# TensorE instead of GpSimd spreads the maxima for the scales of the weight chunks, and the chunks get four staging buffers

## The chip, the cores and the metric

One core of one Trainium2 chip runs the kernel. The metric is the device time of one execution in microseconds (us); lower is better. TensorE (PE in the profile, with its weight loads as PEld), VectorE (DVE), ScalarE (ACT), GpSimd (POOL) and SyncE (SP, which issues the transfers here) each work through their own instructions in order and wait for each other at semaphores.

## The reference

The kernel computes one decoder layer for 32 batches of 128 tokens, 1024 features wide. Only the first of three phases matters here:

```python
x = x + _L0_attn_ref(_layernorm(x, axis=-1), ...)     # attention, 32 heads of 32
    qkv = x @ attn_qkvw + attn_qkvb                    # [1024, 3072] weights
    scores = einsum('bhqd,bhkd->bhqk', q, k) * scale;  probs = softmax(scores)
    ctx = einsum('bhqk,bhkd->bhqd', probs, v);         return ctx @ attn_ow + attn_ob
x = x + _L0_xattn_ref(ctx_4096, ctx_4096, _layernorm(x))
x = x + _L0_ffn_ref(_layernorm(x), weight, bias)       # int8-quantised matmul
```

## The kernel before, in words

Phase 1 computes attention up to ctx. The float32 QKV weights are held as two float16 parts, HI and LO, so that three float16 products give nearly float32 results. They come in 12 chunks of 256 columns (1 MB each), in the order 8, 9, 0, 4, 1, 5, 10, 11, 2, 6, 3, 7; "chunk n" below is the n-th in this order, c its column block. Columns 8 to 11 are V, 0 to 3 are Q, 4 to 7 are K.

One chunk takes these steps. SP loads it into the staging tile `w_stage`. DVE takes the largest magnitude in each partition (`chunk_max`, L493). POOL finds the largest over all 128 partitions (`partition_all_reduce`, L341). A chain of small POOL instructions makes power-of-two scales (L329 to L361): `w_scaled` is signalled at L344, `scales_done` at the end; a Q chunk has three more instructions than a V chunk, a K chunk five more, and chunk 7, the last V chunk, four of its own. ACT makes the HI part (L403), DVE the LO part (L500), and `w_lo` then lets TensorE use the chunk.

The batches are worked on in 16 groups of two. A group is 12 slots. A slot with s % 3 = 0 is a V slot (matmuls of 512 columns, L676, in two half units around the attention work), the others are QK slots for a quad of four heads (L694, Q before and K after the attention work). A quad j computed in slot s has its scores in slot s+3, the reciprocal of its sums and its normalisation (POOL, L380, "norm" below) in slot s+4, and the transposes of its probabilities (L713) and the product with V (L739) in slot s+5. So TensorE's slot 6 opens with the transposes of quad 0, slot 7 with quad 1, slot 9 with quad 2.

In the first group each slot also does chunk work: chunks 0 and 1 ahead of the slots, 2 and 3 in slot 0, and chunk s+3 in slot s for s = 1 to 8. Later groups run as a loop without it. DVE's slot has the maximum at its start and the LO part at its end; POOL's slot does the chunk first and the norm after it; ACT makes the HI part before the exponentials. Two staging buffers alternate. Slot 1 needs chunk 3, slot 4 chunk 5, slot 6 chunk 7, slot 7 chunk 9 and slot 10 chunk 11.

Of the kernel before, what the change touches and what calls it, by code (L numbers as in the profile page):

```python
# [5 lines left out]
F32 = mybir.dt.float32  # L6
# [78 lines left out]
def phase1(nc, sb, pb, sem, dram, shared):  # L85
# [23 lines left out]
    bmax = sb("bias_max", [P, 2, NC_QKV], F32)  # L109
    wmax = sb("w_max", [P, 2, NC_QKV], F32)  # L110
# [17 lines left out]
    w_in = [sem("w_in0"), sem("w_in1")]  # L128
# [54 lines left out]
    early = 2  # L183
    late = {0: (2, 3), **{s: (s + 3,) for s in range(1, NC_QKV - 3)}}
# [26 lines left out]

    def acc_of(s, n):

        return acc[(5 * (s // 3) + (0, 1, 3)[s % 3] + n) % 2]


    def sp_chunk(sp, n):
        c = order[n]
        if n >= 2:
            sp.wait_ge(w_lo, n - 1)  # L220
            sp.wait_ge(w_hi, n - 1)
        sp.dma_start(stage[:, n % 2, :, :], w_d[:, c * CW:(c + 1) * CW].rearrange("(k p) n -> p k n", p=P)
                     ).then_inc(w_in[n % 2], 16)
# [4 lines left out]
    def sp_slot(sp, g, par, s, first, last):  # L228
# [4 lines left out]
        if first and s == 0:  # L233
            for n in late[0]:
                sp_chunk(sp, n)
        if first:
            for n in late.get(s + 1, ()):
                sp_chunk(sp, n)
# [83 lines left out]
    def gpsimd(po):  # L322
# [10 lines left out]
        def chunk(n):  # L333
# [6 lines left out]
            po.wait_ge(w_absmax, n + 1)  # L340
            g.partition_all_reduce(wmax[:, 1, c:c + 1], wmax[:, 0, c:c + 1], P, ABSMAX).then_inc(w_allmax, 1)  # L341
# [57 lines left out]
    def scalar(ac):  # L399
        def chunk(n):  # L400
            c = order[n]
            ac.wait_ge(w_scaled, n + 1)
            nc.scalar.activation(w[:, HI, :, c * CW:(c + 1) * CW], stage[:, n % 2, :, :], ACT.Copy,  # L403
                                 scale=wsc[:, 0, c:c + 1]).then_inc(w_hi, 1)
# [33 lines left out]
        def slot(g, par, s, first, last, tail=False):  # L438
# [49 lines left out]
    def vector(ve):  # L488
        v = nc.vector
        def chunk_max(n):  # L490
            c = order[n]
            ve.wait_ge(w_in[n % 2], 16 * (n // 2 + 1))
            v.tensor_reduce(wmax[:, 0, c:c + 1], stage[:, n % 2, :, :], AX.XY, ALU.max, apply_absolute_value=True).then_inc(w_absmax, 1)  # L493

        def chunk(n):
# [4 lines left out]
            v.scalar_tensor_tensor(out=w[:, LO, :, c * CW:(c + 1) * CW], in0=stage[:, n % 2, :, :],  # L500
# [152 lines left out]
    def tensor(pe):  # L653
        t = nc.tensor

        def transpose_x(g, kt):
# [8 lines left out]
            ins.then_inc(xT_tr, 1)  # L665

# [37 lines left out]
        def slot(g, par, s, first, last, tail=False):  # L704
            def quad(lag):
                return quad_at(g, s, lag, first, tail)
            if quad(PV_LAG):
                gq, j = quad(PV_LAG)
                for b in range(GB):
# [20 lines left out]
            if quad(PV_LAG):  # L730
# [10 lines left out]
                ins.then_inc(pv_ready, 1)  # L741
            if s >= 4 and not last:
# [4 lines left out]
        pe.wait_ge(shared["consts_ready"], shared["consts_n"])  # L747
        for kt in range(KT):
# [733 lines left out]
```

## Time and profile before

| | us |
|---|---|
| median of 3 runs | 2393.16 (2388.41 to 2396.15) |
| span of the profiled execution | 2392.0 |
| TensorE busy in it | 2014.8 (84%) |
| DVE busy | 1592.2 (67%) |
| ACT busy | 1043.6 (44%) |
| POOL busy | 532.9 (22%) |
| mean granted TensorE clock | 0.954 of 2.4 GHz |

No separate time of the profiled execution is given beside its span; the span is 1.2 us under the median of the timed runs. Busy shares are means over the whole span. In the 40 slices of the page (60 us each) TensorE stands at 1, 4, 3 and 4 tenths in the first four and at 9 tenths in the next eighteen, so the first 240 us differ from the rest.

### The profile page before, as it was taken

To read this page: it belongs to the slowest core of one execution; us is meant where nothing else is said; L and a number is where in the kernel's file an instruction comes from. 1 tells how busy PE (TensorE), PEld (TensorE's weight loads), DVE (VectorE), ACT (ScalarE), POOL (GpSimd) and SP (SyncE) were. 2 spreads that over 40 slices of the span, in tenths; PEclk is the share of its full clock that TensorE was granted. 3 is DMA by queue.
4 is the path that set the end of the run, shared out by engine and by line. 5 is a ranking of instruction groups with operands and counts; after the bars stand their busy time and mean duration, and the time that the engine had idled before them with its cause. 6 is when DMAs were issued, how large, how long until landed. Compare 5 with 4: busy or idle time off the path is not lost.

```text
span 2392.0 us, 47973 instructions
## 1 busy us (share of the span) xinstructions
PE 2014.8 (84%) x15576; PEld 1367.4 (57%) x15576; DVE 1592.2 (67%) x3805; ACT 1043.6 (44%) x2949; POOL 532.9 (22%) x520
## 2 busy tenths in 40 slices
PE   1434999999999999999999998749999999995776
PEld 0223677777777777777777776525545455453332
DVE  3334656656665665666666566557888888885998
ACT  1132455555555555555555555422222222225775
POOL 1122221121222121222211121121111111112776
PEclk9766999999999999999999999859999999997999
DMA  3221223322322323232232324452222232221222
GB/s 104 74 81 57 63 84 98 95 83 85 98 83 82 97 89 91 84 98 82 85 97 84 97 85 137 130 194 90 79 85 99 79 104 80 95 85 49 88 88 97
DMA packets 153838, 218.70 MB, mean 91 GB/s; under 512 B 17952, under 2 KB 99872, under 8 KB 153632
## 3 DMA queue, kind: packets, MB, share of 16 engines
q1 hardware_dynamic: 153632, 216.08, 27.9%
q8 instruction: 114, 1.87, 0.3%
q14 instruction: 92, 0.75, 0.1%
HBM read 146.81 MB, written 69.21 MB: 90 GB/s over the span
## 4 chain that ended last, share of the span: by engine, by line
issue 39%; DVE 23%; PE 19%; POOL 8%; ACT 4%; DMA 4%; SPq 1%; DVEq 1%; POOLq 0%; ACTq 0%
PE acc L694 7%; POOL probs L380 6%; PE acc L676 4%; DMA qk_bounce<-qk_parts 3%; DVE ln_newton L78 3%; PE oproj L1020 2%; DVE ln_newton L77 2%; DVE ln_newton L76 2%; ACT row L922 2%; PE probsT_ps L713 1%; DVE x L943 1%; DVE out_sb L1285 1%; PE trans L1029 1%; DVE out_sb L1281 1%; DVE col_squares L1008 1%
## 5 line engine op out<-in xcount | busy, mean ns | idle before, releaser
L694 PE MATMUL acc<-xnT,qkv_w 128*128 128x256 f16 x6144 | 721.5, 277 | 39.0 <-DVE qkv_w L500 23.8
L694 PEld LDWEIGHTS acc<-xnT,qkv_w 128*128 128x128 f16 x6144 | 608.5, 99 | 120.8 <-issue 17.8
L432 ACT ACTIVATE probs<-scores,neg_max,exp_scale 128x128 f32<-128x128 f32 x1024 | 456.0, 466 | 133.3 <-DVE neg_max L584 133.3
L380 POOL TENSOR_TENSOR probs<-probs,prob_recips 128x512 f32<-128x512 f32 x256 | 265.2, 1057 | 1082.2 <-DVE prob_recips L574 1074.7
L676 PE MATMUL acc<-qkv_w,xnT 128*128 128x512 f16 x1536 | 360.4, 385 | 41.9 <-DVE qkv_w L500 38.5
L1020 PE MATMUL oproj<-wo,ctxT_in 128*128 128x512 f16 x1536 | 358.6, 381 | 18.0 <-DMA ctxT_in<-attn_ctx 9.4
L423 ACT ACTIVATE qk<-acc,qk_bias_scaled,w_scales 128x256 f32<-128x256 f32 x256 | 147.9, 579 | 306.7 <-PE acc L694 268.5
L676 PEld LDWEIGHTS acc<-qkv_w,xnT 128*128 128x128 f16 x1536 | 148.9, 99 | 209.3 <-issue 60.5
L1020 PEld LDWEIGHTS oproj<-wo,ctxT_in 128*128 128x128 f16 x1536 | 148.6, 98 | 197.4 <-issue 30.0
L582 DVE TENSOR_REDUCE score_max<-scores 128x4 f32<-128x512 f32 x256 | 172.6, 674 | 68.8 <-PE scores L727 68.7
L432 ACT ACTIVATION_READ_ACCUMULATOR probs<-scores,neg_max,exp_scale 128x1 f32 x1024 | 217.5, 212 | 0.0
L713 PE MATMUL probsT_ps<-ident,probs 128*128 128x128 f32 x1024 | 140.5, 281 | 60.8 <-POOL probs L380 49.9
L886 POOL TENSOR_TENSOR x_in<-x_in,o_bias 128x1024 f32<-128x1024 f32 x32 | 76.8, 2400 | 470.9 <-DMA x_in<-in_x 470.9
L562 DVE COPY probsT<-probsT_ps 128x512 f32<-128x512 f32 x256 | 164.0, 680 | 24.3 <-PE probsT_ps L713 12.7
L713 PEld LDWEIGHTS probsT_ps<-ident,probs 128*128 128x128 f32 x1024 | 120.4, 144 | 80.6 <-POOL probs L380 56.1
L566 DVE SCALAR_TENSOR_TENSOR ctxT<-pv_ps,ctx_scale,ctxT 128x256 f16<-128x256 f32 x128 | 61.4, 480 | 148.8 <-ACT ctxT L448 148.8
L539 DVE TENSOR_TENSOR xnT<-xT_ps,xnT 128x256 f16<-128x256 f32 x122 | 51.6, 423 | 127.5 <-ACT xnT L414 127.4
L1344 PE MATMUL ffn<-cbT,cxT 128*128 128x512 f16 x512 | 122.1, 383 | 6.8 <-ACT cxT L1219 6.8
L739 PE MATMUL pv_ps<-probsT,v 128*32 128x128 f32 x2048 | 87.4, 285 | 42.3 <-DVE probsT L562 21.9
L620 DVE SCALAR_TENSOR_TENSOR v<-acc,w_scales,v_bias 128x256 f32<-128x256 f32 x128 | 56.0, 479 | 99.1 <-PE acc L676 99.1
L546 DVE CAST qk_parts<-qk 128x256 f16<-128x256 f32 x256 | 73.3, 286 | 68.6 <-DMA qk_bounce<-qk_parts 50.1
L727 PE MATMUL scores<-k_stack,q_stack 96*128 96x128 f16 x1024 | 80.7, 222 | 41.3 <-ACT probs L432 23.1
(135 smaller groups left out, 2412.9 us busy)
## 6 DMA issues: line engine op xcount, KB each, us to landing
qk_bounce<-qk_parts SPq DMA_DIRECT2D x512, 64.0 KB
x_group<-in_x SPq DMA_DIRECT2D x16, 1024.0 KB, 5.4
q_stack<-qk_bounce SPq DMA_DIRECT2D x128, 128.0 KB, 2.4
k_stack<-qk_bounce SPq DMA_DIRECT2D x128, 128.0 KB, 2.4
attn_ctx<-ctxT SPq DMA_DIRECT2D x32, 512.0 KB, 3.2
ctxT_in<-attn_ctx SPq DMA_DIRECT2D x32, 512.0 KB, 5.2
x_in<-in_x SPq DMA_DIRECT2D x32, 512.0 KB, 5.9
c<-in_ctx SPq DMA_DIRECT2D x32, 512.0 KB, 3.3
```

The source lines that it names most:

```text
L380: nc.gpsimd.tensor_tensor(probs[:, j % 2, b, :, :], probs[:, j % 2, b, :, :], rsum[:, j % 2, b, :].rearrange("p (h a) -> p h a", a=1).to_b ...
L423: nc.scalar.activation(qk32[:, n, :], bank[:, 0:GT], ACT.Identity, scale=wsc[:, 5, c:c + 1], bias=bscaled[:, jj:jj + 1]).then_inc(qk_evac, 1)
L432: ins = nc.scalar.activation(probs[:, j % 2, b, h, :], sc_ps[b][:, h, :], ACT.Exp, bias=negm[:, j % 2, b, h:h + 1], scale=escale[:, 0, j / ...
L562: v.tensor_copy(pT[:, b, :, :], pT_ps[b][:, :, :]).then_inc(pT_evac, 1)
L582: v.tensor_reduce(mx[:, j % 2, b, :], sc_ps[b][:, :, :], AX.X, ALU.max).then_inc(max_done, 1)
L676: ins = t.matmul(acc_of(s, 0)[:, :], xT[par][:, xp, kt, b * S:(b + 1) * S], w[:, wp, kt, 2 * H + half * 512:2 * H + (half + 1) * 512], sta ...
L694: ins = t.matmul(acc_of(s, n)[:, 0:GT], w[:, wp, kt, col:col + P], xT[par][:, xp, kt, :], start=(kt == 0 and xp == wp), stop=(kt == KT - 1 ...
L713: ins = t.transpose(pT_ps[b][:, h, :], probs[:, j % 2, b, h, :], ident[:, :])
L727: ins = t.matmul(sc_ps[b][:, h, :], qst[0:STACK, j % 4, h, tok], kst[0:STACK, j % 4, h, tok], start=True, stop=True)
L739: ins = t.matmul(pv_ps[h * HD:(h + 1) * HD, b, :], vv[pq][:, b, head * HD:(head + 1) * HD], pT[:, b, h, :], start=True, stop=True, skip_gr ...
L1020: ins = t.matmul(a_ps[half][:, :], cin[par][:, xp, kt, :], wo[:, wp, kt, half * 512:half * 512 + 512], start=(kt == 0 and xp == wp), stop= ...
L1344: ins = t.matmul(m_ps[par][half][:, :], cxT[par][:, kt, :], cbT[:, kt, half * 512:half * 512 + 512], start=(kt == 0), stop=(kt == KT - 1))
```

## The change

After it, DVE's row maxima of a chunk (one column, 128 partitions) are the stationary operand of a float32 matmul, repeated over 128 columns, with the identity as the moving one (`spread`). The result, in a bank of `probsT_ps`, holds every row maximum in each partition, and DVE reduces it along the free dimension (`chunk_allmax`). The bias maxima are taken the same way, from a new tile of 12 rows. Only the one `partition_all_reduce` near the end of phase 1, for the output weights, stays on POOL. There are four staging buffers: the two of `w_stage`, the V tile of odd groups and the tile `cT`. Chunks 0 to 3 load at the start, chunks 4 and 5 in SP's slot 0, chunk s+5 in slot s. In the first group ACT makes a HI part at the end of its slot, DVE makes the LO part at the start of the next slot (in slot 0: after the two reductions), and TensorE's transposes of probabilities also wait for the last `chunk_allmax`.

```diff
+    brows = sb("bias_rows", [NC_QKV, CW], F32)
...
+    stages = [stage[:, 0, :, :], stage[:, 1, :, :],
+              vv[1][:, :, :].rearrange("p b h -> p (b h)").rearrange("p (k n) -> p k n", k=KT),
+              cT[:, :, :, :, :].bitcast(F32).rearrange("p b r k s -> p (b r k s)").rearrange("p (k n) -> p k n", k=KT)]
+    stage_of = (0, 1, 2, 3, 0, 1, 2, 3, 0, 1, 2, 0)
...
+    ahead = 4
+    loads = {0: (4, 5), **{s: (s + 5,) for s in range(1, NC_QKV - 5)}}
...
+    def spread_ps(n):
+        return pT_ps[n % 2][:, 0, :]
...
+        if use_of[n]:
+            before = max(m for m in range(n) if stage_of[m] == stage_of[n])
+            sp.wait_ge(w_lo, before + 1)
+            sp.wait_ge(w_hi, before + 1)
...
         sp_x(sp, 0)
-        for n in range(early):
+        sp_chunk(sp, 0)
+        sp.dma_start(brows[:, :], b_d.rearrange("(c n) -> c n", c=NC_QKV)).then_inc(b_rows_in, 16)
+        for n in range(1, ahead):
             sp_chunk(sp, n)
...
-            po.wait_ge(w_absmax, n + 1)
-            g.partition_all_reduce(wmax[:, 1, c:c + 1], wmax[:, 0, c:c + 1], P, ABSMAX).then_inc(w_allmax, 1)
             po.wait_ge(w_allmax, n + 1)
...
             if n == 0:
-                po.wait_ge(b_absmax, 1)
-                g.partition_all_reduce(bmax[:, 1, :], bmax[:, 0, :], P, ABSMAX).then_inc(b_allmax, 1)
                 po.wait_ge(b_allmax, 1)
+                po.wait_ge(bias_in, 32)
...
-            if first:
-                for n in late.get(s, ()):
-                    chunk(n)
             if quad(SCORES_LAG):
                 exps(quad(SCORES_LAG), 0)
...
             if quad(SCORES_LAG):
                 exps(quad(SCORES_LAG), 1)
+            if first:
+                for n in late.get(s, ()):
+                    chunk(n)
...
+        def chunk_allmax(n):
+            c = order[n]
+            ve.wait_ge(w_spread, n + 1)
+            v.tensor_reduce(wmax[:, 1, c:c + 1], spread_ps(n), AX.X, ALU.max).then_inc(w_allmax, 1)
...
             if first:
+                for n in late.get(s - 1, ()) if s > 1 else ():
+                    chunk(n)
                 for n in late.get(s, ()):
                     chunk_max(n)
+                if s == 0:
+                    for n in late[0]:
+                        chunk_allmax(n)
+                    for n in late[0]:
+                        chunk(n)
...
             if first:
-                for n in late.get(s, ()):
-                    chunk(n)
+                for n in late.get(s, ()) if s else ():
+                    chunk_allmax(n)
...
+        def spread(n):
+            c = order[n]
+            pe.wait_ge(w_absmax, n + 1)
+            wait(pe, w_allmax, n - 1)
+            t.matmul(spread_ps(n), wmax[:, 0, c:c + 1].to_broadcast([P, P]), ident[:, :], start=True, stop=True
+                     ).then_inc(w_spread, 1)
...
             if quad(PV_LAG):
                 gq, j = quad(PV_LAG)
+                if first:
+                    pe.wait_ge(w_allmax, min(s + 3, NC_QKV))
...
+            if first:
+                for n in late.get(s, ()):
+                    spread(n)
...
         pe.wait_ge(shared["consts_ready"], shared["consts_n"])
+        spread(0)
+        pe.wait_ge(b_diag, 1)
+        t.matmul(bmx_ps, shared["ones"][0:NC_QKV, :], brows[:, 0:NC_QKV], start=True, stop=True).then_inc(b_spread, 1)
+        spread(1)
         for kt in range(KT):
             transpose_x(0, kt)
```

Three places of the instruction order. First POOL around chunk 2, the Q chunk of slot 0. Before, two ISA rows stand ahead of its scale chain and one ahead of the next chunk's:

```order
L341 ISA
L341 ISA w_max<-w_max 128x1
L329 ISA
L329 TENSOR_SCALAR w_scales<-w_max 128x1
L330 TENSOR_SCALAR w_scales<-w_scales 128x1
L331 TENSOR_SCALAR w_scales<-w_scales 128x1
L344 TENSOR_SCALAR w_scales<-w_scales 128x1
L346 TENSOR_SCALAR w_scales<-w_scales 128x1
L351 TENSOR_SCALAR w_scales<-w_max,bias_max 128x1
```

The same chain after the change:

```order
L347 TENSOR_SCALAR w_scales<-w_max 128x1
L348 TENSOR_SCALAR w_scales<-w_scales 128x1
L349 TENSOR_SCALAR w_scales<-w_scales 128x1
L360 TENSOR_SCALAR w_scales<-w_scales 128x1
L362 TENSOR_SCALAR w_scales<-w_scales 128x1
L366 TENSOR_SCALAR w_scales<-w_max,bias_max 128x1
```

The three ISA rows are gone and the arithmetic is the same.

Second DVE in slot 5 (QK) of the first group. Before, the maximum of chunk 8 opens the slot, the LO part (L500) closes it, and the maximum of chunk 9 follows in slot 6:

```order
L493 TENSOR_REDUCE w_max<-w_stage 128x1
L546 CAST qk_parts<-qk 128x256
L548 TENSOR_TENSOR qk_parts<-qk,qk_parts 128x256
L574 RECIPROCAL prob_recips<-prob_sums 128x8
L582 TENSOR_REDUCE score_max<-scores 128x4
L584 TENSOR_SCALAR neg_max<-score_max,exp_scale 128x4
...
L539 TENSOR_TENSOR xnT<-xT_ps,xnT 128x256
L500 SCALAR_TENSOR_TENSOR qkv_w<-w_stage,w_scales,qkv_w 128x8x256
L493 TENSOR_REDUCE w_max<-w_stage 128x1
L562 COPY probsT<-probsT_ps 128x512 x2
```

After, the LO part of chunk 7 (L520, staged in `ctxT`) and the maximum of chunk 8 (L508) open the slot, and the reduction of the spread maxima (L513) closes it:

```order
L520 SCALAR_TENSOR_TENSOR qkv_w<-ctxT,w_scales,qkv_w 128x8x256
L508 TENSOR_REDUCE w_max<-w_stage 128x1
L566 CAST qk_parts<-qk 128x256
L568 TENSOR_TENSOR qk_parts<-qk,qk_parts 128x256
L601 RECIPROCAL prob_recips<-prob_sums 128x8
L609 TENSOR_REDUCE score_max<-scores 128x4
L611 TENSOR_SCALAR neg_max<-score_max,exp_scale 128x4
...
L559 TENSOR_TENSOR xnT<-xT_ps,xnT 128x256
L513 TENSOR_REDUCE w_max<-probsT_ps 128x1
L520 SCALAR_TENSOR_TENSOR qkv_w<-w_stage,w_scales,qkv_w 128x8x256
L508 TENSOR_REDUCE w_max<-w_stage 128x1
```

The LO part has moved one slot later, and a reduction stands between the slot's attention work and it.

Third TensorE at the start of the program and in slot 6 (V). Before, the first five rows are:

```order
L664 MATMUL xT_ps<-ident,x_group 128x128 x2
L664 MATMUL pv_ps<-ident,x_group 128x128 x2
L664 MATMUL scores<-ident,x_group 128x128 x4
L664 MATMUL xT_ps<-ident,x_group 128x128 x2
L664 MATMUL pv_ps<-ident,x_group 128x128 x2
```

After, three matmuls for maxima come first; the last four rows below are slot 6 up to its second half unit:

```order
L706 MATMUL probsT_ps<-ident,w_max 128x128
L797 MATMUL acc<-bias_rows,ones 128x12
L706 MATMUL probsT_ps<-ident,w_max 128x128
L698 MATMUL xT_ps<-ident,x_group 128x128 x2
L698 MATMUL pv_ps<-ident,x_group 128x128 x2
...
L757 MATMUL probsT_ps<-ident,probs 128x128 x8
L718 MATMUL acc<-qkv_w,xnT 128x512 x12
L783 MATMUL pv_ps<-probsT,v 32x128 x8
L706 MATMUL probsT_ps<-ident,w_max 128x128
```

The transposes of x now stand behind the spreads of chunks 0 and 1, and a spread stands ahead of the second unit of slots 0 to 8.

## Rows read from the trace of the kernel before

**Rows 1.** Busy time by stretch: us, then each engine, clock, DMA share, GB/s.
```profile
93.00:274.00 181.00, 99.03 (x645) 66.99 (x645) 76.00 (x126) 51.11 (x134) 43.76 (x120) 0.72 0.22 68
274.00:358.00 84.00, 81.41 (x754) 62.00 (x753) 52.88 (x132) 44.91 (x162) 16.32 (x16) 1.00 0.28 88
```

**Rows 2.** Waits, 19 to 266 us: total us, times, longest us.
```profile
ACT qkv_w L403 <- POOL w_scales L344: 154.9, 12, 27.3
```

**Rows 3.** Timeline of chunks 2 and 4 to 5: start us, duration us, engine, line.
```profile
68.03 0.25 POOL L329 TENSOR_SCALAR w_scales<-w_max 128x1 f32<-128x1 f32 x1 [7.52 <-issue]
...
71.90 2.35 DVE L500 SCALAR_TENSOR_TENSOR qkv_w<-w_stage,w_scales,qkv_w 128x2048 f16<-128x2048 f32 x1 [6.55 <-POOLq L370]
...
85.84 0.25 POOL L329 TENSOR_SCALAR w_scales<-w_max 128x1 f32<-128x1 f32 x1 [7.33 <-issue]
...
90.43 2.35 DVE L500 SCALAR_TENSOR_TENSOR qkv_w<-w_stage,w_scales,qkv_w 128x2048 f16<-128x2048 f32 x1 [16.18 <-POOLq L370]
...
96.43 0.41 POOL L341 PARTITION_ALL_REDUCE w_max<-w_max  x1 [6.08 <-issue]
...
103.77 0.25 POOL L329 TENSOR_SCALAR w_scales<-w_max 128x1 f32<-128x1 f32 x1 [6.93 <-issue]
```

**Rows 4.** Timeline of chunk 6, a V chunk.
```profile
139.29 0.25 POOL L329 TENSOR_SCALAR w_scales<-w_max 128x1 f32<-128x1 f32 x1 [7.22 <-issue]
...
140.45 2.00 ACT L403 ACTIVATE qkv_w<-w_stage,w_scales 128x2048 f16<-128x2048 f32 x1 [4.20 <-POOL w_scales L344]
```

**Rows 5.** Timeline of the start, up to TensorE's first weights.
```profile
6.10 5.43 SPq L302 DMA_DIRECT2D v_bias<-in_qkvb  x1
...
11.66 4.47 DVE L493 TENSOR_REDUCE w_max<-w_stage 128x1 f32<-128x2048 f32 x2
...
14.30 0.66 PE L664 MATMUL xT_ps<-ident,x_group 128*128 128x128 f32 x2 [14.30 <-ACT x_group L409]
...
18.66 0.85 DVE L539 TENSOR_TENSOR xnT<-scores,xnT 128x256 f16<-128x256 f32 x2
...
57.16 7.28 PE L676 MATMUL acc<-qkv_w,xnT 128*128 128x512 f16 x24 [38.52 <-DVE qkv_w L500]
```

**Rows 6.** Transfers: size, median us from issue to landing.
```profile
v_bias<-in_qkvb SPq DMA_DIRECT2D x1, 512.0 KB, 9.4
```

**Rows 7.** Timeline, DVE in slot 2: a split, then LayerNorm's statistics.
```profile
112.76 0.28 DVE L546 CAST qk_parts<-qk 128x256 f16<-128x256 f32 x1
...
113.42 2.46 DVE L521 BATCH_NORM_STATS2 ln_stats<-x_group 128x6 f32<-128x512 f32 x4
```

**Rows 8.** Timeline, DVE in slot 10: score maximum to `xnT`.
```profile
256.67 0.69 DVE L582 TENSOR_REDUCE score_max<-scores 128x4 f32<-128x512 f32 x1 [1.26 <-PE scores L727]
...
259.83 0.42 DVE L539 TENSOR_TENSOR xnT<-xT_ps,xnT 128x256 f16<-128x256 f32 x1 [0.70 <-ACT xnT L414]
```

**Rows 9.** Timeline, the norms of quads 0 to 2, and a LO part.
```profile
178.17 2.04 POOL L380 TENSOR_TENSOR probs<-probs,prob_recips 128x512 f32<-128x512 f32 x2 [0.18 <-POOL qk_bias_scaled L356]
...
198.73 2.35 DVE L500 SCALAR_TENSOR_TENSOR qkv_w<-w_stage,w_scales,qkv_w 128x2048 f16<-128x2048 f32 x1
...
198.83 4.16 POOL L380 TENSOR_TENSOR probs<-probs,prob_recips 128x512 f32<-128x512 f32 x2 [0.18 <-POOL exp_scale L361]
...
239.36 4.12 POOL L380 TENSOR_TENSOR probs<-probs,prob_recips 128x512 f32<-128x512 f32 x2 [0.18 <-POOL exp_scale L361]
```

**Rows 10.** Timeline, slots 6 and 7: TensorE, then a DVE row.
```profile
179.26 2.12 PE L713 MATMUL probsT_ps<-ident,probs 128*128 128x128 f32 x8 [11.11 <-POOL probs L380]
...
186.44 2.75 PE L676 MATMUL acc<-qkv_w,xnT 128*128 128x512 f16 x12
...
202.03 2.12 PE L713 MATMUL probsT_ps<-ident,probs 128*128 128x128 f32 x8 [12.84 <-POOL probs L380]
...
208.92 0.69 DVE L582 TENSOR_REDUCE score_max<-scores 128x4 f32<-128x512 f32 x1 [3.65 <-PE scores L727]
```

**Rows 11.** Timeline, TensorE's first instruction of the second group.
```profile
266.17 1.04 PE L713 MATMUL probsT_ps<-ident,probs 128*128 128x128 f32 x8
```

More of the change, by code:

```diff
@@ L126, in phase1 @@
     xT_ps = pb("xT_ps", [P, GT], F32)
-    w_in = [sem("w_in0"), sem("w_in1")]
+    stages = [stage[:, 0, :, :], stage[:, 1, :, :],
+              vv[1][:, :, :].rearrange("p b h -> p (b h)").rearrange("p (k n) -> p k n", k=KT),
+              cT[:, :, :, :, :].bitcast(F32).rearrange("p b r k s -> p (b r k s)").rearrange("p (k n) -> p k n", k=KT)]
+    stage_of = (0, 1, 2, 3, 0, 1, 2, 3, 0, 1, 2, 0)
+    use_of = tuple(stage_of[:n].count(stage_of[n]) for n in range(NC_QKV))
+    bmx_ps = acc[1][:, 0:NC_QKV]
+    w_in = [sem(f"w_in{i}") for i in range(4)]
+    b_rows_in = sem("bias_rows_in")
+    b_diag = sem("bias_diag")
+    b_spread = sem("bias_spread")
+    w_spread = sem("w_spread")
     bias_in = sem("bias_in")
@@ L218, in sp_chunk @@
         c = order[n]
[L219 to L223, printed above, removed]
+        if use_of[n]:
+            before = max(m for m in range(n) if stage_of[m] == stage_of[n])
+            sp.wait_ge(w_lo, before + 1)
+            sp.wait_ge(w_hi, before + 1)
+        sp.dma_start(stages[stage_of[n]], w_d[:, c * CW:(c + 1) * CW].rearrange("(k p) n -> p k n", p=P)
+                     ).then_inc(w_in[stage_of[n]], 16)
     def sp_x(sp, g):
@@ L232, in sp_slot @@
             sp_x(sp, g + 1)
-        if first and s == 0:
-            for n in late[0]:
-                sp_chunk(sp, n)
         if first:
-            for n in late.get(s + 1, ()):
+            for n in loads.get(s, ()):
                 sp_chunk(sp, n)
@@ L402, in chunk @@
             ac.wait_ge(w_scaled, n + 1)
-            nc.scalar.activation(w[:, HI, :, c * CW:(c + 1) * CW], stage[:, n % 2, :, :], ACT.Copy,
+            nc.scalar.activation(w[:, HI, :, c * CW:(c + 1) * CW], stages[stage_of[n]], ACT.Copy,
                                  scale=wsc[:, 0, c:c + 1]).then_inc(w_hi, 1)
@@ L499, in chunk @@
             ve.wait_ge(w_hi, n + 1)
[L500 removed]
+            v.scalar_tensor_tensor(out=w[:, LO, :, c * CW:(c + 1) * CW], in0=stages[stage_of[n]],
                                    scalar=wsc[:, 0, c:c + 1], in1=w[:, HI, :, c * CW:(c + 1) * CW],
@@ L631, in vector @@
         chunk_max(0)
+        ve.wait_ge(b_rows_in, 16)
+        v.tensor_reduce(bmax[0:NC_QKV, 0, 0:1], brows[:, :], AX.X, ALU.max, apply_absolute_value=True).then_inc(b_absmax, 1)
+        ve.wait_ge(b_absmax, 1)
+        ve.wait_ge(shared["consts_ready"], shared["consts_n"])
+        v.tensor_scalar(brows[:, 0:NC_QKV], ident[0:NC_QKV, 0:NC_QKV], bmax[0:NC_QKV, 0, 0:1], None, ALU.mult
+                        ).then_inc(b_diag, 1)
+        chunk_allmax(0)
+        ve.wait_ge(b_spread, 1)
+        v.tensor_copy(bmax[:, 1, :], bmx_ps).then_inc(b_allmax, 1)
         chunk_max(1)
-        ve.wait_ge(bias_in, 32)
-        v.tensor_reduce(bmax[:, 0, :], bcol[:, :].rearrange("p (c j) -> p c j", j=2), AX.X, ALU.max, apply_absolute_value=True
-                        ).then_inc(b_absmax, 1)
+        chunk_allmax(1)
         for kt in range(KT):
```

4 lines of the change are left out of this document (2 added, 2 removed).

## The prediction

> **What bounds the kernel now.** I read the busy time by stretch first. From 274 us on TensorE is busy 81.4 of 84 us at the full clock; from 93 to 274 us it is busy 99.0 of 181 us at a granted clock of 0.72, a mix of 1.2 and 2.4 GHz, and no other engine is fuller [rows 1]. So the loop groups are TensorE's, and the first group is paced by something else. The waits name it: ACT's HI parts stood 154.9 us in total waiting for POOL's scale [rows 2]. The timeline shows why. After the LO part of chunk 4 at 90.43 POOL does nothing else, yet its all-reduce starts at 96.43 (6.08 us "issue" ahead) and the scale chain at 103.77 (6.93 us more) [rows 3]. The all-reduce itself is 0.41 us; with what stands around it it costs 6.1 + 0.4 + 6.9 = 13.4 us, 13 times up to 266 us (12 chunks and the biases). The instruction order has an ISA row at each of the two gaps, and both vanish with the all-reduce.
>
> The mark for the gain is where the second group starts on TensorE, 266.17 us [rows 11]. Nothing in the loop or in the later phases changes, so what this mark moves, the end moves.
>
> **What the change removes, and what paces then.** Twelve chunk steps without 13.4 us would be 161 us, but the first group can't take them all: the chunk work remains a serial ring, now through the end of DVE's slot. I follow it slot by slot. D(s) is when DVE finishes the reduction of the spread maxima of slot s, P is from there until the LO part can start.
>
> Parts of the ring. P for a Q chunk is 0.1 us of signalling and 71.90 - 68.03 = 3.9, so 4.0; for a K chunk 90.43 - 85.84 = 4.6, so 4.7 [rows 3]; for a V chunk 0.1 + 1.16 to the HI part + 2.0 for it + 0.1 = 3.4 [rows 4]; for chunk 7, with four more small POOL instructions of the length of the others (a K chunk has five more than a V chunk), 4.3. LO part 2.35 [rows 3], maximum 4.47 / 2 = 2.2 [rows 5], one split of Q or K 113.42 - 112.76 = 0.66 and LayerNorm statistics 2.4 [rows 7]. From the first score maximum to the end of `xnT`, with ACT's four exponentials between, 259.83 + 0.42 - 256.67 = 3.6 [rows 8].
>
> New operations. A spread is a float32 matmul of 128 x 128; the nearest are the transposes of x, two in 0.66 us at the start [rows 5], so 0.35 to 0.5 with its weight load and the signal; I take 0.5. The reduction of 128 values from PSUM is bounded below by a very small DVE instruction and above by the 0.69 us of the 512-value one [rows 8]; nearer to a quarter of it plus a fixed part, I take 0.3. The LO part, maximum, scales and HI part are as before. The extra bias row transfer (12 KB) and its two small DVE instructions lie under chunk 1's landing or cost under 1 us, counted in the next line.
>
> Start. DVE ends maximum 0 at 13.9, reduces at 15.1, ends maximum 1 at 17.6; the spread of chunk 1 releases TensorE's transposes of x at 18.3 instead of 14.30, and the work up to `xnT` that took 19.51 - 14.30 = 5.2 us ends at 23.5 [rows 5]. ACT then makes HI 0 and 1 until 27.1. POOL's first chain now waits for the bias transfers, which landed at 6.10 + 9.4 = 15.5 [rows 5, 6] and now queue behind two more chunks. Everything ahead of them, 3.6 MB, took those 15.5 us, so 2 MB more are at most 9 us; between 15.5 and 24.5 I take 22. LO 0 runs 25.2 to 27.5, the end of chain 1 waits behind it (below), LO 1 ends at 30.7. TensorE's V unit starts there, not at 57.16: 26.5 us gained, nearly all that two chunk and one bias reductions cost.
>
> Slot 0: two maxima (35.1), TensorE's half unit until 35.8, spreads and reductions (37.0, the first 36.7), P 4.0 (40.7), LO 2 (43.1). Chain 3 stands behind LO 2, 4.6 more (47.7), LO 3 (50.1), V's evacuation 0.9: 51.0.
> Slot 1: 2.2 + 0.66 + 0.3, D(1) = 54.1; spread 4 hides behind the split.
> Slot 2: 4.0 + 2.35 + 2.2 + 1.3 + 2.4 + 0.3 = 12.6, D = 66.7.
> Slot 3: 4.7 + 2.35 + 2.2 + spread 0.5 + half unit 4 (2.75 at the full clock [rows 10], 5.1 at half) + 0.1 + 0.9 + 0.3 = 15.1, D = 81.7; LayerNorm's coefficients lie beside the half unit.
> Slot 4: 3.4 + 2.35 + 2.2 + 3.6 + 0.3 = 11.9, D = 93.6.
> Slot 5: 4.3 + 2.35 + 2.2 + 0.8 + 3.6 + 0.3 = 13.6, D = 107.1.
> Slot 6: here POOL's norm comes into the ring. It stands behind the chunk's chain, and TensorE's transposes open the slot: 4.0 + 3.2 for the first norm behind a LO part, then 189.19 - 179.26 = 9.9 for TensorE's slot [rows 10], spread 0.5, 0.1, evacuation 0.9, 0.3: 18.9, D = 126.0.
> Slot 7: 4.7 + 3.2 + 6.9 from transposes to the score maximum (208.92 - 202.03) [rows 10] + 3.6 + 0.3 = 18.7, D = 144.7.
> Slot 8: 4.0 + 2.35 + 2.2 + 1.2 + 3.6 + 0.3 = 13.7, D = 158.4.
> Chain 11 then takes 4.7 and the norm of quad 2 starts at 163.2, where it started at 239.36; before, 26.8 us lay from there to the second group [rows 9, 11], and I keep them: 190.0 us.
>
> Sum: 266.2 - 190.0 = 76.2 us off. 2392.0 - 76.2 = **2315.8, forecast 2316 us**. The median of the runs shown is 1.2 us above the span, so the sum serves for both.
>
> Waits that TensorE newly has: spread s+3 stands ahead of the second unit of its slot and waits for DVE's maximum, which is late because the LO part now precedes it; behind it wait the second unit, the K or V evacuation and the next scores. That is in the ring where it ends last (slot 3). The wait of the transposes for the last reduction is met earlier than the norm in every slot. SP's loads: chunk 8 to 11 each leave over a slot before they are needed, so with four buffers no load ends last.
>
> **The shared path of DVE and POOL.** Two norms take 2.04 us alone, and 4.16 when a LO part started 0.10 us before them [rows 9]: the difference is nearly the 2.35 us of the LO part. After the change both are released at the same instant, so I charge 3.2 to the first norm and put chain 3 behind LO 2. The Trainium skill's page "SBUF — State Buffer", section "SBUF: two separate sides", says that DVE with two SBUF inputs and GpSimd reading SBUF take an exclusive lock for a whole instruction, and that whichever starts first wins. The trace agrees (4.16 against 2.04); by this rule a norm that starts first would leave DVE waiting instead, which shortens the norms of slots 6, 7 and 9 by 2.1 us each, and the sum would be 2310.
>
> **Rivals.**
> The whole 161 us (2231 us): for it, POOL is named in 154.9 us of waits [rows 2]; against it, the ring above, which nothing in the change shortens. 0.03.
> A faster ring (about 2297): the three transposes and units at half clock in slots 6, 7 and 9 run at 2.4 GHz, since TensorE idles for shorter. That is 3.4 us each in slots 6 and 9, 3 in slot 7, 1.3 in slot 3, and the norms start ahead of the LO parts, 6 more. Against it, TensorE still stands some 6 to 10 us before each of those slots, and after 11.11 and 12.84 us it began at 2.12 us for eight transposes, half the speed of the 1.04 at 266.17 [rows 10, 11]. 0.12.
> A slower ring (about 2350): the small POOL instructions stand behind DVE's in each chunk (2.35 x 9 = 21) and the biases land late (31 instead of 22, 9). DVE waits for the chain in slots 1 to 8, so there is nothing to stand behind. 0.12.
> Slower than before (about 2440): the 6.9 us ahead of L329 belong not to the all-reduce but to any scale chain after a wait, and so do the 6.1. Then the change removes 0.4 us a chunk and puts the chain 5 us later in DVE's slot, ten times: 50 us. It decides from a leftover of 76 / 12 = 6.4 us a chunk on. Against it, norms start 0.18 us after POOL's last instruction [rows 9], and no ISA row is left. 0.02.
>
> **Numbers.** The likeliest case, 0.71, reaches from 2298 (spread and reduction at 0.5 together, 3 us; the clock's 8 and the lock's 6) to 2338 (both at 1.1, 3; biases 9; chains blocked in three slots 7; 3 for a half clock in the tail). The faster and slower rings overlap its ends, and the two outer cases hold 0.05, so this is also the range. This measurement can't tell 0.3% (7 us) from no change. All cases but the last lie beyond it: faster 0.97, same 0.01, slower 0.02.
>
> **What would show it.** The second group's first TensorE instruction near 190 us; no "issue" gap ahead of POOL's scale chains; TensorE's first weights near 31 us; slots 6 and 7 longest, about 19 us each, with TensorE waiting for POOL's norm; two norms at 4.2 us behind LO parts; the loop groups unchanged. I am wrong if POOL still idles 6 us ahead of a chain, if a chunk's load is late, or if the ring turns elsewhere than through DVE's slot end.

## The result, and the profile of the changed kernel

The changed kernel takes 2324.74 us (median of 4 runs, 2320.2 to 2326.7) against 2392.05 us for the kernel before in the same measurement: ratio 0.9711 [0.9689, 0.9733], 67 us less. The profiled execution took 2320.2 us, its span is 2318.4 us, 73.6 us below the span before. The forecast was 2316 us, with a range of 2298 to 2338.

The busy time by stretch of the changed kernel, cut at its own marks (us, then PE, PEld, DVE, ACT, POOL, clock, DMA share, GB/s):

```profile
19.00:93.00 74.00, 44.60 (x245) 29.41 (x244) 45.98 (x65) 27.48 (x40) 21.08 (x84) 0.77 0.37 121
93.00:190.00 97.00, 64.33 (x478) 45.45 (x477) 50.60 (x86) 35.77 (x108) 31.40 (x68) 0.81 0.18 56
186.00:270.00 84.00, 81.94 (x757) 62.49 (x756) 53.17 (x133) 44.99 (x163) 16.30 (x16) 1.00 0.28 89
```

Against [rows 1], the part of the first group behind 93 us is TensorE's for 66% of the time instead of 55%, and a loop group still fills it. The second group starts on TensorE 83.1 us earlier than in [rows 11]:

```profile
183.11 1.04 PE L757 MATMUL probsT_ps<-ident,probs 128*128 128x128 f32 x8
```

The waits between 19 and 200 us (total, times, longest) show what now paces the first group:

```profile
POOL w_scales L347 <- DVE w_max L513: 82.3, 9, 10.9
DVE qkv_w L520 <- POOLq L385: 37.5, 9, 4.6
ACT qkv_w L418 <- POOL w_scales L360: 30.1, 6, 8.9
```

ACT's 154.9 us of waiting for POOL [rows 2] are 30.1. POOL, which everybody waited for, now waits 82.3 us for DVE's reduction, and DVE waits 4 us nine times for POOL's scale chain: a ring between the two, as forecast. POOL's row at the head of such a chain tells it too. Where the chains of [rows 3] began behind 7 us of "issue", these begin 0.4 us after DVE's reduction has started, and name DVE:

```profile
63.20 0.21 POOL L347 TENSOR_SCALAR w_scales<-w_max 128x1 f32<-128x1 f32 x1 [8.62 <-DVE w_max L513]
...
78.49 0.22 POOL L347 TENSOR_SCALAR w_scales<-w_max 128x1 f32<-128x1 f32 x1 [10.87 <-DVE w_max L513]
...
90.04 0.21 POOL L347 TENSOR_SCALAR w_scales<-w_max 128x1 f32<-128x1 f32 x1 [8.90 <-DVE w_max L513]
```

83.1 us less at the second group, but only 73.6 us less at the end: some 10 us were given back later. SP's loads of the next group's x mark the groups. Those of the first and the last loop group, in the kernel before:

```profile
274.32 0.42 SPq L226 DMA_DIRECT2D x_group<-in_x  x1
...
1364.90 0.42 SPq L226 DMA_DIRECT2D x_group<-in_x  x1
```

and in the changed kernel:

```profile
190.34 0.42 SPq L245 DMA_DIRECT2D x_group<-in_x  x1
...
1293.15 0.42 SPq L245 DMA_DIRECT2D x_group<-in_x  x1
```

Between them lie 13 groups: 1090.6 us before (83.89 each), 1102.8 after (84.83 each). So 84.0 us are gained at the first mark, 12.2 given back in the loop, and 1.9 gained behind it (1027.1 against 1025.2 us from the last mark to the span's end): 73.7. Yet no instruction of the loop was changed. In the loop (275 to 1290 us) TensorE has one wait that has grown, here in the changed kernel:

```profile
PE scores L771 <- DMA k_stack<-qk_bounce: 11.4, 11, 1.4
```

In the kernel before it was 4.2 us in 5 times. The 7 us more are a part of the 12.2; the rest is not at one wait. These transfers are SP's, which sends every Q and K unit through DRAM and back (`qk_bounce`), 16 pairs a group, and waits some 450 us of the 1015 for its own bounces to land, in both kernels.

### The profile page after: what moved, and what is told of

The parts are those of the page before. It is cut to its first block, busy times and chain, and to the rows that moved or that the text cites. A ratio compares the mean times of both kernels' runs of the same rounds, so it can differ in the third digit from the quotient of the medians.

```text
span 2318.4 us, 47985 instructions
## 1 busy us (share of the span) xinstructions
PE 2013.0 (87%) x15602; PEld 1370.7 (59%) x15602; DVE 1597.2 (69%) x3819; ACT 1043.5 (45%) x2949; POOL 528.5 (23%) x507
## 4 chain that ended last, share of the span: by engine, by line
issue 52%; DVE 21%; POOL 12%; PE 7%; ACT 3%; DMA 3%; SPq 1%; DVEq 1%; POOLq 0%; ACTq 0%
POOL probs L395 10%; DVE ln_newton L76 2%; DMA qk_bounce<-qk_parts 2%; PE oproj L1071 2%; DVE ln_newton L77 2%; DVE ln_newton L78 2%; DVE out_sb L1336 2%; ACT row L973 2%; DVE x L994 1%; PE trans L1080 1%; DVE col_squares L1059 1%; POOL x_bias L1247 1%; DVE out_sb L1332 1%; DVE ln_stats L998 1%; DVE row_max L1320 1%
## 5 line engine op out<-in xcount | busy, mean ns | idle before, releaser
L568 DVE TENSOR_TENSOR qk_parts<-qk,qk_parts 128x256 f16<-128x256 f32 x256 | 108.9, 425 | 9.7 <-DVE qk_parts L566 1.1
L973 ACT ACTIVATE row<-x,ln_newton 128x1024 f32 (+1 forms) x32 | 39.7, 1241 | 160.3 <-DVE ln_newton L1007 160.3
```

Source lines behind the costliest of these rows:

```text
L568: v.tensor_tensor(qks[:, n, LO, :], qk32[:, n, :], qks[:, n, HI, :], ALU.subtract).then_inc(qk_split, 1)
```

## The experiments

The kernels ran in three sets, the first four together, then the next four and the last four, each set on its own chip; each ratio is to runs of the kernel before in the same set.

**The changed kernel again**, as the base for the others.

> The changed kernel once more, as the base for its variants on this chip. First group: TensorE's second group starts near 183 us, as in its first profile. Both theories on the loop: theory A (the loop groups, 13 of them, are a little longer than before because SP's transfer chain paces them and its issue instructions now stall at other places) and theory B (chance of that one profile) differ here: A expects some 84.8 us per loop group again against 83.9 before, and a total of 2320 to 2327; B expects 83.9 and a total near 2312.

Measured: 2329.83 us, ratio 0.9691 [0.9675, 0.9707]. The x marks are at 191.25 and 1296.30, 85.0 us a group; the second group starts on TensorE at 184.03. The first group and the long loop groups repeat, as theory A had it. The total lies 3 us above A's range, and so does this set's kernel before lie higher, at 2402.32 instead of 2392.05.

**Eight semaphore increments on SP ahead of the loop**, which shift SP's loop by eight instructions.

```
+        for _ in range(8):
+            settle(sp, shared)
```

> The changed kernel with 8 more semaphore increments on SP between the first group and the loop; they cost under 1 us themselves and change nothing else. Theory A (where SP's stalls fall depends on where its instructions lie in the program): the places of the long issues in the loop shift and the group time changes, by up to 1 us a group, 13 us in all, in either direction. Rival B (the placement of data or the extra bias transfer makes the loop slower): nothing moves, within 3 us of the unpadded kernel.

Measured: 2326.25 us, ratio 0.9676 [0.966, 0.9693], 84.93 us a group. The time is 3.6 us lower, with overlapping intervals, and the group stays: no effect of eight can be seen.

**POOL's norm ahead of its chunk chain** in each slot of the first group.

```
-            if first:
-                for n in late.get(s, ()):
-                    chunk(n)
...
+            if first:
+                for n in late.get(s, ()):
+                    chunk(n)
```

> The changed kernel with one order changed: in a slot of POOL the normalisation of the probabilities comes ahead of the chunk's scale chain, no more behind it. If the ring of the prediction is right, TensorE's slots 6, 7 and 9 lose the wait of 4.0 + 3.2, 4.7 + 3.2 and 4.7 + 3.2 us, and are then paced by DVE's LO part and maximum (4.0 to 4.7, 2.35 and 2.2, which now run beside TensorE's transposes): 10 to 20 us less in all. If another wait ends last in those slots (the spread behind DVE's maximum), under 5 us.

Measured: 2321.72 us, ratio 0.9654 [0.9635, 0.9673]; the second group starts on TensorE at 176.52, 7.5 us earlier. That is 8 us less where 10 to 20 were expected: the direction is right, the size was missed. TensorE's waits between 105 and 160 us name what took the norm's place:

```profile
PE pv_ps L783 <- DVE probsT L589: 8.7, 2, 4.7
PE pv_ps L783 <- DVE ctxT L593: 6.6, 1, 6.6
```

DVE's copies for the PV products stand behind the slot's LO part and maximum in its program, so a TensorE that gets its probabilities sooner waits there.

**Two staging buffers instead of four.**

```
-    stage_of = (0, 1, 2, 3, 0, 1, 2, 3, 0, 1, 2, 0)
+    stage_of = (0, 1, 0, 1, 0, 1, 0, 1, 0, 1, 0, 1)
...
-    ahead = 4
-    loads = {0: (4, 5), **{s: (s + 5,) for s in range(1, NC_QKV - 5)}}
+    ahead = 2
+    loads = {0: (2, 3, 4), **{s: (s + 4,) for s in range(1, NC_QKV - 4)}}
```

> The changed kernel with two staging buffers instead of four: only two chunks load at the start, chunk s+4 in slot s. By the ring each chunk's buffer is free at the start of the slot before the one that needs it, so only chunks 2 and 3 are late, by a transfer of 5 us each with its wait: 5 to 10 us slower than with four. If the four buffers carry a good part of the gain, 20 us or more.

Measured: 2330.63 us, ratio 0.9693 [0.9674, 0.9711]; 0.8 us above the four buffers, within the error, where 5 to 10 were expected. The next group's x mark is 3.1 us later (194.39). The buffers carry next to nothing of the gain.

**The kernel before, once more,** for the loop of this chip.

> The kernel before, once more, for its loop groups on this chip. If the 1.1 us more per loop group come with the change (theory A or B), its mean loop group is 83.9 us again and the surplus of SP's transfer issues over their usual length some 12 us in 13 groups, against 27 in the changed kernel; if chips or chance make them, it is near 85.

Measured: 2404.25 us in one run, x marks at 271.15 and 1370.82, 84.59 us a group. Neither 83.9 nor 85: most of the 0.94 us by which the loop group had grown in the first pair of traces lies between these two traces of the same kernel (84.59 against 83.89, 9.1 us over 13 groups). TensorE is busy 5.3 us longer in the second (1060.3 against 1055.0), so its own pace is a part of that. A difference of some tenths of a microsecond a group between two single traces shows nothing by itself.

**The kernel before with the extra transfer** of the bias rows.

```
+    brows = sb("bias_rows", [NC_QKV, CW], F32)
...
+        sp.dma_start(brows[:, :], b_d.rearrange("(c n) -> c n", c=NC_QKV)).then_inc(b_rows_in, 16)
...
+        ve.wait_ge(b_rows_in, 16)
```

> The kernel before with one more transfer at the start, the 12 bias rows into a tile of their own that is placed as in the changed kernel; nothing uses them. Theory B (the extra transfer or the data's placement slows the loop): loop groups near 85 us and a total 10 to 14 us above before. Rival: no effect, within 3 us, and loop groups of 83.9.

Measured: 2402.52 us, ratio 1.0005 [0.9988, 1.0022], 84.27 us a group. The transfer does nothing to the loop.

**The changed kernel with GpSimd's all-reduce kept**: four buffers, the new order and the new start stay, the scales of the chunks come by the old way.

```
-            v.tensor_reduce(wmax[:, 1, c:c + 1], spread_ps(n), AX.X, ALU.max).then_inc(w_allmax, 1)
...
+            po.wait_ge(w_absmax, n + 1)
+            g.partition_all_reduce(wmax[:, 1, c:c + 1], wmax[:, 0, c:c + 1], P, ABSMAX).then_inc(w_allmax, 1)
```

> The changed kernel with one part undone: POOL's all-reduce finds the maxima of the weight chunks again, and the spread matmuls, DVE's reductions of them and TensorE's wait for those are left out. Four buffers, the new order of LO parts and HI parts, and the new bias maxima stay. If the gain is the 13.4 us around each all-reduce, this kernel is near the one before: a slot costs POOL 13.4 + 3.9 to 4.6 and in places a norm, so 2380 to 2400. If buffers and order carried a part of it, under 2370.

Measured: 2394.13 us, ratio 0.9981 [0.997, 0.9992]. Nearly the whole gain is gone, and both "issue" gaps are back (POOL's timeline of this kernel):

```profile
100.55 0.41 POOL L359 PARTITION_ALL_REDUCE w_max<-w_max  x1 [5.96 <-issue]
...
108.28 0.25 POOL L347 TENSOR_SCALAR w_scales<-w_max 128x1 f32<-128x1 f32 x1 [7.32 <-issue]
```

This shows the main step: of the 2.9 points of gain 0.19 come from the rest of the change, and the other 2.7 hang on the all-reduce with its 13.7 us. It also rules out the rival by which the gap belonged to any chain after a wait: the chains of the changed kernel follow waits of 7 to 11 us without a gap, and with the all-reduce the gap is back. What the spreads would give in the old order of HI and LO parts was not tried, so how much of the 2.7 points needs the new order beside them is open.

One more thing stands in this trace. SP's part of this kernel is that of the changed kernel, instruction for instruction, but its loop group is 84.58 us, as in the kernel before in the same set (84.59).

**The x load issued by ACT instead of SP**, in the changed kernel.

```
-            wait(sp, xT_tr, 8 * (g + 1))
-            settle(sp, shared)
-            sp_x(sp, g + 1)
+            pass
...
+            if s == 0 and not last and not tail:
+                wait(ac, xT_tr, 8 * (g + 1))
+                settle(ac, shared)
+                sp_x(ac, g + 1)
```

> The changed kernel with the load of the next group's x issued by ACT in its slot 0 instead of by SP. If SP's serial chain of bounce transfers paces the loop groups, they lose SP's issue and the 3 us by which the bounce behind the 1 MB load lands late, up to 3 us a group until TensorE's own 81.5 us are reached: 15 to 35 us less. If TensorE paces the loop, under 4 us.

Measured: 2316.59 us, ratio 0.9663 [0.9644, 0.9682]; its groups take 84.08 us, 0.92 less than with the load on SP, 12 us over 13 groups. TensorE's wait for `k_stack` in the loop falls from 12.2 us to 2.6:

```profile
PE scores L773 <- DMA k_stack<-qk_bounce: 2.6, 4, 1.0
```

So SP does pace a part of the loop. By the medians of the two sets the edit gives 13 us, by the two ratios (0.0028) 7 us, with intervals that overlap, so its size is unsure; the expected 15 to 35 us are missed either way. The late bounce behind the load, which was to give 3 us a group, has not gone. With the load on ACT a bounce beside it still takes 5.1 us to the next issue, in other groups up to 7.3:

```profile
270.28 1.10 SPq L292 DMA_DIRECT2D qk_bounce<-qk_parts  x2
275.35 0.56 SPq L297 DMA_DIRECT2D q_stack<-qk_bounce  x1
```

All bounces of a group take 57.5 us to their next issues, against 57.9 with the load on SP. What SP saves is the load's own place in its stream: 1.9 us from a stack's issue over the load to the bounce are 1.0 without it, and that is the 0.92.

**Sixty-four increments on SP ahead of the loop**, since eight had moved nothing.

```
+        for _ in range(64):
+            settle(sp, shared)
```

> The changed kernel with 64 semaphore increments on SP ahead of the loop, eight times as many as in the run with 8. The open question is why SP's long transfer issues in the loop add up to more after the change. Theory A: they depend on where SP's instructions stand in its program, so a shift of 64 instructions moves them: the mean loop group leaves 84.8 to 85.1 by 0.3 us or more and the time 2327 by 4 us or more, in either direction. Rival: the place plays no part, the group stays at 84.8 to 85.1 and the time at 2325 to 2332.

Measured: 2348.76 us, ratio 0.9771 [0.9734, 0.9809], 86.58 us a group. The increments run once, ahead of the loop, and the loop gets 1.6 us a group longer, 20.5 us over 13 groups: nearly all of the 19 us by which this kernel is slower than the unpadded one. SP's timeline shows where: at the turn of the loop, around the x load with which every second group opens. Without the increments (changed kernel again):

```profile
870.27 0.58 SPq L301 DMA_DIRECT2D q_stack<-qk_bounce  x1
871.64 0.42 SPq L245 DMA_DIRECT2D x_group<-in_x  x1
872.41 1.12 SPq L294 DMA_DIRECT2D qk_bounce<-qk_parts  x2
```

and with 64:

```profile
710.92 0.58 SPq L301 DMA_DIRECT2D q_stack<-qk_bounce  x1
714.61 0.43 SPq L245 DMA_DIRECT2D x_group<-in_x  x1
716.89 1.14 SPq L294 DMA_DIRECT2D qk_bounce<-qk_parts  x2
```

From the stack's issue to the x load it takes 3.7 us instead of 1.4, and on to the bounce 2.3 instead of 0.8. The mean over the six turns is 3.9 and 2.1 against 1.4 and 0.8, 3.9 us more. Behind it the first bounce needs 5.0 us to the next issue instead of 6.5, which gives 1.5 back, and slightly longer steps elsewhere add 1.2, so that two groups take 173.6 us against 170.0. No wait stands at this place; it is SP's own stream that is late. TensorE feels it as its wait for K:

```profile
PE scores L773 <- DMA k_stack<-qk_bounce: 30.0, 12, 4.4
```

Over the 13 groups that wait is 34.0 us against 12.3, and TensorE's wait for `ctxT` falls from 17.0 to 8.5. Another 7.7 us are TensorE's own: its granted clock over the loop is 0.98, where the changed kernel again has 1.00, and it is busy for 1068.1 us instead of 1060.4:

```profile
194.42:1320.00 1125.58, 1068.06 (x9761) 813.82 (x9759) 682.88 (x1702) 585.06 (x2106) 211.81 (x208) 0.98 0.29 87
```

So what stands ahead of the loop in SP's program can change the loop's time, which the run with eight had seemed to rule out. That it does so by the place of the loop, and not in another way, is theory A's reading; no run separates the two.

**The kernel before with the x load on ACT.**

> The kernel before, with the load of the next group's x issued by ACT instead of SP. In the changed kernel this gave 13 us (2316.6 against 2329.8, the two in different calls). If SP's chain of bounce transfers paces the loop of both kernels alike, this one gains 10 to 15 us as well, at a mean group near 84.0. If SP paces the loop only since the change, as the long issues there suggest, it gains under 5 us. I expect 5 to 13: the loop groups of the kernel before were 84.3 to 84.6 on this chip's runs, some 0.4 shorter than after the change.

Measured: 2398.18 us, ratio 0.9978 [0.9958, 0.9997]: 5.5 us less, at the low end of what was expected; 83.95 us a group, near what the changed kernel has with this edit (84.08). SP's waits for DVE in the loop, 0.7 us in the changed kernel (SP is hardly ever early) and 12.7 in the repeat of the kernel before, are 20.0 us here, and 8.6 in the changed kernel with the load on ACT:

```profile
SPq L55 <- DVE qk_parts L550: 20.0, 23, 1.8
```

**Both edits in the changed kernel**, norm first and x load on ACT.

> The changed kernel with both edits: POOL's norm ahead of its chunk chain (8 us alone) and the x load on ACT (13 us alone). The first acts in the first group, the second in the loop, so they should add up: about 2308, range 2303 to 2313. If the loop gave back what the first group gains, as after the change itself, it ends at 2316 like the x load alone.

Measured: 2312.88 us, ratio 0.9632 [0.9605, 0.9659], at the upper edge of the range. The second group starts at 176.63 on TensorE, as with the norm first alone, and a group takes 84.34 us, 0.26 more than with the x load alone, though SP's program is the same (3.4 us over 13 groups, of which TensorE is busy 2.2 us longer; the rest has no explanation here). By the two ratios (0.9632 against 0.9663) the norm gives its 7 us here as well, by the medians 4 us; that the edits add up is borne out by the first and not settled by the second.

**DVE's LO part and maximum behind its PV copies**, on top of these.

```
-            if first:
-                for n in late.get(s - 1, ()) if s > 1 else ():
-                    chunk(n)
-                for n in late.get(s, ()):
-                    chunk_max(n)
...
             if quad(PV_LAG):
...
             if quad(CTX_LAG):
...
+            if first:
+                for n in late.get(s - 1, ()) if s > 1 else ():
+                    chunk(n)
+                for n in late.get(s, ()):
+                    chunk_max(n)
```

> The run before this one, and in the first group DVE's LO part and chunk maximum stand behind its copies of the PV results and the context instead of ahead of them. With the norm first TensorE waited there for DVE's copies, 4.7 us at 113.7, 6.6 at 131.8 and 4.0 at 156.7. If these waits are on the path, the first group gets shorter by another 3 to 8 us: about 2303. Rival: the chunk ring (LO part, maximum, spread, reduction) is what ends last, and starting the LO part later in the slot makes it later by as much as TensorE gains, or more: 2308 to 2320.

Measured: 2308.0 us, ratio 0.9605 [0.9578, 0.9632]. The second group starts on TensorE 10.3 us earlier:

```profile
166.36 1.04 PE L759 MATMUL probsT_ps<-ident,probs 128*128 128x128 f32 x8
```

TensorE's waits for DVE's PV copies are gone, and DVE's waits for POOL between 93 us and the second group fall from 21.2 us (five times) to this:

```profile
DVE qkv_w L522 <- POOLq L383: 7.3, 4, 4.3
```

The copies fill the time in which DVE had stood before POOL's chain, so the LO part loses little by standing behind them. TensorE does wait longer ahead of the spreads for DVE's maximum, 16.2 us instead of 7.2, but that is less than it gains: the rival, by which the ring takes back all of it, falls by the first group, which gained more than the expected 3 to 8 us. The total doesn't decide it: 2308.0 is 5 us above the expected 2303 and at the rival's lower edge. Of the 10.3 us the span keeps 6.8 and the median 4.9; a loop group takes 84.46 us. This is the fastest version: 3.95% below the kernel before, where the change itself had 2.9 to 3.1%.

## Why the prediction was right, and where it was not

The predicted time was 8.7 us below the median and 2.4 us below the profiled span. The mechanism of the first group was right. That the sum met the span so closely is in part luck: two errors of opposite sign cancel for the most part. The second group came 6.9 us earlier than forecast, and the loop took 12.2 us longer.

**The gaps.** "Both vanish with the all-reduce" held: no scale chain of the changed kernel has an "issue" gap, and keeping the all-reduce brought back 5.96 + 0.41 + 7.32 us a chunk and took all but 0.19 points of the gain. The rival "slower than before" is out by the same run.

**The ring.** The forecast said that a ring through DVE's slot end would leave 76 of 161 us. Reading the end of each slot's reduction (L513) off DVE's timeline gives the forecast's D(s):

| slot | 1 | 2 | 3 | 4 | 5 | 6 | 7 | 8 | norm of quad 2 | second group |
|---|---|---|---|---|---|---|---|---|---|---|
| forecast, us | 54.1 | 66.7 | 81.7 | 93.6 | 107.1 | 126.0 | 144.7 | 158.4 | 163.2 | 190.0 |
| measured, us | 50.8 | 63.1 | 78.4 | 90.0 | 103.2 | 120.7 | 139.2 | 152.4 | 157.1 | 183.1 |

Slots 2 to 8 took 101.6 us where the forecast had 104.3. Four of the rows behind it, DVE's from the end of slot 2 to the end of slot 3:

```profile
62.84 0.27 DVE L513 TENSOR_REDUCE w_max<-probsT_ps 128x1 f32<-128x128 f32 x1
67.71 2.35 DVE L520 SCALAR_TENSOR_TENSOR qkv_w<-w_stage,w_scales,qkv_w 128x2048 f16<-128x2048 f32 x1 [4.59 <-POOLq L385]
69.98 2.28 DVE L508 TENSOR_REDUCE w_max<-v 128x1 f32<-128x2048 f32 x1
...
78.12 0.28 DVE L513 TENSOR_REDUCE w_max<-probsT_ps 128x1 f32<-128x128 f32 x1
```

The chain of this K chunk is 67.71 - 63.11 = 4.6 us (forecast 4.7), the slot 15.3 (15.1). Of the 6.9 us by which the second group came earlier than forecast, 3.3 lie ahead of D(1), 2.7 in slots 2 to 8, 0.1 in the last chain, and 0.8 in the tail (26.0 us instead of the 26.8 kept from before).

**The start.** The biases had landed by 20.4 us, where I took 22 between 15.5 and 24.5, and the chain went on at once; TensorE's first weights came at 29.01 (forecast 30.7):

```profile
20.41 0.26 POOL L366 TENSOR_SCALAR w_scales<-w_max,bias_max 128x1 f32<-128x1 f32 x1 [3.81 <-DMA v_bias<-in_qkvb]
...
29.01 4.13 PE L718 MATMUL acc<-qkv_w,xnT 128*128 128x512 f16 x12 [7.18 <-DVE qkv_w L520]
```

**The new operations.** A spread's two passes take 0.76 to 0.80 us together in the start, the reduction 0.28:

```profile
13.96 0.76 PE L706 MATMUL probsT_ps<-ident,w_max 128*128 128x128 f32 x2 [13.96 <-DVE w_max L508]
...
116.26 0.49 PE L706 MATMUL probsT_ps<-ident,w_max 128*128 128x128 f32 x2
```

where I had 0.5 and 0.3. The reduction is as forecast. The spread is so in slot 6, at 0.49, but not at the start, where it takes over half as much again as the forecast's upper bound. That cost little: in most slots the spread stands beside other work of DVE, a split or the end of a unit.

**Slots 6 and 7** were the longest ones, 17.5 and 18.5 us (forecast 18.9 and 18.7). Slot 6 was faster by part of what the rival "faster ring" had. The unit behind the transposes took 3.49 us, where before the change it was

```profile
181.18 4.15 PE L676 MATMUL acc<-qkv_w,xnT 128*128 128x512 f16 x12
```

and TensorE's whole slot took 9.1 us with the spread in it, against 9.9 before without one; I had added 0.5 us for the spread. The second unit took 2.75 us, as before:

```profile
110.45 2.02 PE L757 MATMUL probsT_ps<-ident,probs 128*128 128x128 f32 x8 [6.03 <-POOL probs L395]
112.27 3.49 PE L718 MATMUL acc<-qkv_w,xnT 128*128 128x512 f16 x12
115.69 0.64 PE L783 MATMUL pv_ps<-probsT,v 128*32 128x128 f32 x16
116.26 0.49 PE L706 MATMUL probsT_ps<-ident,w_max 128*128 128x128 f32 x2
116.59 0.38 PE L698 MATMUL xT_ps<-ident,x_group 128*128 128x128 f32 x2
116.81 2.75 PE L718 MATMUL acc<-qkv_w,xnT 128*128 128x512 f16 x12
```

The transposes themselves still ran at half speed, 2.02 to 2.07 us against 1.04, in all three slots, as forecast; the part of the first group behind 93 us has a granted clock of 0.81 where it was 0.72 [rows 1]. (The terms that the forecast gave for that rival add up to 2299 us, not 2297, and those of the slower ring to 2346, not 2350; the range doesn't depend on it.)

**The path shared by DVE and POOL.** "Chain 3 stands behind LO 2" is seen: from the end of LO 2 to the start of LO 3 it is 4.4 us (forecast 4.6). POOL's rows:

```profile
37.67 2.31 POOL L347 TENSOR_SCALAR w_scales<-w_max 128x1 f32<-128x1 f32 x1 [0.20 <-POOL qk_bias_scaled L371]
...
107.15 4.15 POOL L395 TENSOR_TENSOR probs<-probs,prob_recips 128x512 f32<-128x512 f32 x2 [0.18 <-POOL qk_bias_scaled L371]
```

DVE's, beside them:

```profile
37.56 2.35 DVE L520 SCALAR_TENSOR_TENSOR qkv_w<-v,w_scales,qkv_w 128x2048 f16<-128x2048 f32 x1 [3.44 <-POOLq L385]
...
107.05 2.35 DVE L520 SCALAR_TENSOR_TENSOR qkv_w<-w_stage,w_scales,qkv_w 128x2048 f16<-128x2048 f32 x1 [3.87 <-POOLq L385]
```

A POOL instruction of 0.21 us lasted 2.31 us where a LO part had started 0.11 us before it, and the norms behind LO parts take 4.15 us, against 2.04 alone. The Trainium skill's page "SBUF — State Buffer", section "SBUF: two separate sides", gives the rule (an exclusive lock for a whole instruction, and the first comer holds it); the trace agrees. The LO part started first, by 0.10 us, at all three norms (107, 125 and 157 us), so the variant of 2310 us, with the norms first, did not come about.

**The step that failed** is "nothing in the loop or in the later phases changes, so what this mark moves, the end moves", and "the loop groups unchanged" in the list of what would show it. The loop groups got 0.94 us longer each in the first pair of traces (12.2 us) and 0.47 us in the runs of the first and second set (means of 84.48 for the kernels with the all-reduce, 84.95 for the first four changed ones; 6 us). A reader of the trace could have seen the risk: SP issued its bounces back to back in the loop before as well, and had only 6.2 us of waiting for DVE in 1015, so it had little slack, and what slows its stream can lengthen the group.

What slows it after the change is open. It is not the extra transfer (no effect in the kernel before), not the number of buffers (84.8 us a group with two), not the norm's order (85.07). SP's program alone is not it either: with the all-reduce kept it is the changed kernel's, and the group is 84.58 us. Nor does it all go with the x load off SP: the group is then 83.95 us in the kernel before and 84.08, 84.34 and 84.46 in three changed ones. In the changed kernel single issues of SP are longer than their like, mostly at the same few places of the two-group body within one trace, as here:

```profile
267.94 0.50 SPq L299 DMA_DIRECT2D k_stack<-qk_bounce  x1
268.49 1.48 SPq L301 DMA_DIRECT2D k_stack<-qk_bounce  x1
270.31 1.09 SPq L294 DMA_DIRECT2D qk_bounce<-qk_parts  x2
```

1.48 us instead of the usual 0.57. Added up over 13 groups, the excess is some 27 us in the changed kernel and 12 in the kernel before. With the all-reduce kept it is some 17, though SP's stream is the changed kernel's. Of the changed kernel's long places only two, both bounces, are long there as regularly, and between the two traces of the changed kernel the others differ in part. So the long issues can't depend on the program alone; when they run, beside what, or on which chip must play a part, and that was not tried. The run with 64 increments shows that 20 us can be lost in a loop whose instructions are untouched, but at the loop's turn and not at these issues. That the place of the loop in SP's program is the cause of these 6 to 12 us is not shown.

## What to carry to other kernels

Read what stands around an instruction, not only its own duration: the 0.41 us all-reduce cost 13 to 14 us where it stood between ordinary GpSimd instructions, and a float32 matmul with a 128-value reduction did its work in about 1 us. When such a cost goes from twelve steps, follow the ring that is left slot by slot instead of counting it twelve times (83 of 161 us came). Then ask which engine's stream has little slack in the part that "doesn't change": here it was SP's, and moving one load to another engine, the norm ahead of the chain and the LO part behind the copies took the time from 2324.7 to 2329.8 us down to 2308.0.

## What the runs showed of the hardware

- SP's stream has costs that no wait shows. With 64 semaphore increments ahead of a loop, the turn of the loop took 3.9 us longer and two groups 3.6, and the kernel was 19 us slower; with eight no difference was seen.
- A single transfer issue of SP takes 0.57 us, or up to 1.7 us. In one trace the long ones repeat at a few places of the loop body; in another trace with the same SP program a part of the places is different.
- Behind the 1 MB x load on SP, a bounce of two small transfers takes 6.3 us to the next issue, instead of 3.3 (275.84 to 282.13, and 283.61 to 286.90). With the load on ACT's queue the bounces beside it still took 5 to 7 us, so another queue for the load didn't spare them:

```profile
275.16 0.42 SPq L245 DMA_DIRECT2D x_group<-in_x  x1
275.84 1.13 SPq L294 DMA_DIRECT2D qk_bounce<-qk_parts  x2
282.13 0.50 SPq L299 DMA_DIRECT2D k_stack<-qk_bounce  x1
...
283.61 1.10 SPq L294 DMA_DIRECT2D qk_bounce<-qk_parts  x2
286.90 0.56 SPq L299 DMA_DIRECT2D q_stack<-qk_bounce  x1
```
